# The gate's first average beside the expansion of the second batch, masked keys left out in attention, and four clears of semaphores

## What was changed

In the gate layer there are four buffers in place of two for the normalized input and for the primary half; VectorE runs four chunks ahead of TensorE; the first batch's average stands in VectorE's program between the two batches' chunks; the sigmoid reads the transposed gate and writes a new array in row order; and the loops are written out. In the attention, group `g` of a diagonal unit takes the keys short of the last 32 x `g`: the queries are dealt to the groups in falling order, in place of interleaved, and the mask and the last identity are permuted to match. A stage's semaphores are kept, and cleared together after each of the three first layers' groups of stages and at the end.

```diff
     def sem(self, name):
-        self.sems.append(self.nc.alloc_semaphore(name))
+        Place.made += 1
+        self.sems.append(self.nc.alloc_semaphore(f"{name}_{Place.made}"))
     def clear(self):
-        if self.sems:
-            with self.nc.Block() as block:
-                @block.gpsimd
-                def _(pool):
-                    for s in self.sems:
-                        pool.sem_clear(s)
-            for s in self.sems:
-                self.nc.release_semaphore(s)
+        Place.ended.extend(self.sems)
+        self.sems = []
+def clear_ended(nc):
+    with nc.Block() as block:
+        @block.gpsimd
+        def _(pool):
+            for s in Place.ended:
+                pool.sem_clear(s)
+    for s in Place.ended:
+        nc.release_semaphore(s)
+    Place.ended = []
...
# ema_gate: VectorE after
+                def normalize(t):
+                    if t >= RX:
+                        dve.wait_ge(expanded, t - RX + 1)
+                    dve.tensor_scalar(xn[t % RX][:, :], chunk(xt, t), ...).then_inc(xn_ready, 1)
+                def multiply(t):
+                    dve.wait_ge(sig_ready, t + 1)
+                    if t >= 2:
+                        dve.wait_ge(out_ready, t - 1)
+                    dve.tensor_tensor(prod[t % 2][:, :], chunk(prim, t), chunk(sig, t), ALU.mult).then_inc(prod_ready, 1)
+                def add(t):
+                    dve.wait_ge(out_ready, t + 1)
+                    dve.scalar_tensor_tensor(chunk(xt, t), pso[t % 2][:, :], wb("b_con", 0), chunk(xt, t),
+                                             ALU.add, ALU.add).then_inc(x_added, 1)
+                for t in range(RX):
+                    normalize(t)
                 link(dve.memset(decay[:, :, :], 0.9))
                 for b in range(B):
+                    for t in range(b * CB, (b + 1) * CB):
+                        dve.wait_ge(expanded, t + 1)
+                        dve.tensor_scalar(chunk(prim, t), psp[t % RX][:, :], ...).then_inc(prim_ready, 1)
+                        if t + RX < NC:
+                            normalize(t + RX)
+                    dve.wait_ge(gate_ready, (b + 1) * CB)
                     dve.tensor_tensor_scan(row, decay[:, :, :]..., row, 0.0, ALU.mult, ALU.add).then_inc(averaged, 1)
+                multiply(0)
+                for t in range(NC):
+                    if t + 1 < NC:
+                        multiply(t + 1)
+                    add(t)
# ScalarE after
+                for t in range(NC):
+                    act.wait_ge(averaged, t // CB + 1)
+                    act.activation(chunk(sig, t).rearrange("p (h w) -> p h w", w=WW), rows(t), ACT.Sigmoid).then_inc(sig_ready, 1)
...
# additive_attention
+            def reach(m, diagonal, g):
+                return m * P - (g * 32 if diagonal else 0)
-                                some = th[(x * QG + g) % TH][:, :, 0:m * P]
+                                some = th[(x * QG + g) % TH][:, :, 0:reach(m, diagonal, g)]
-                                        mm = pe.matmul(ps_s[k % 2][32 * j:32 * (j + 1), h:h + c], w2[:, g, :],
+                                        mm = pe.matmul(ps_s[k % 2][32 * j:32 * (j + 1), h:h + c], w2[:, QG - 1 - g, :],
-                            ins = dve.tensor_scalar(th[i % TH][:, j, 0:m * P], g_flat[:, bass.ds(key0 * P, m * P)],
-                                                    f_flat[:, bass.ds(tile * QB + (QG * j + g), 1)], None, ALU.add)
+                            ins = dve.tensor_scalar(th[i % TH][:, j, 0:keys], g_flat[:, bass.ds(key0 * P, keys)],
+                                                    f_flat[:, bass.ds(tile * QB + (QG * (QG - 1 - g) + j), 1)], None, ALU.add)
-                            ins = dve.tensor_tensor(et[k % 2][:, whole, :], ps_e[:, whole, :], cm("later"), ALU.mult)
+                            ins = dve.tensor_tensor(by_row(et[k % 2][:, whole, :]), by_row(ps_e[:, whole, :]),
+                                                    cm("later").rearrange("p (g j r) -> p j g r", j=QG, g=QG), ALU.mult)
-                                mm = pe.transpose(ps_x[s][:, j * P:(j + 1) * P], wn[s][:, j, :], cm("ident"))
+                                mm = pe.matmul(ps_x[s][:, j * P:(j + 1) * P], wn[s][:, j, :],
+                                               cm("ident").rearrange("p (j g r) -> p g j r", j=QG, g=QG),
+                                               start=True, stop=True)
```

More of the change, by code:

```diff
@@ L67, in sem @@
     def sem(self, name):
-        self.sems.append(self.nc.alloc_semaphore(name))
+        Place.made += 1
+        self.sems.append(self.nc.alloc_semaphore(f"{name}_{Place.made}"))
         return self.sems[-1]
     def clear(self):
-        if self.sems:
-            with self.nc.Block() as block:
-                @block.gpsimd
-                def _(pool):
-                    for s in self.sems:
-                        pool.sem_clear(s)
-            for s in self.sems:
-                self.nc.release_semaphore(s)
+        Place.ended.extend(self.sems)
+        self.sems = []
+    ended = []
+    made = 0
+def clear_ended(nc):
[7 more added lines that the diff above has]
+    Place.ended = []
 class Steps:
@@ L792, in ema_gate @@
 def ema_gate(nc, xt, cm, wb, gscale, gshift):
+    RX = 4
     with ExitStack() as ctx:
@@ L798, in ema_gate @@
         gate = p.sb("gate", [P, B, WW, HH])
+        sig = p.sb("gate_rows", [P, N])
         decay = p.sb("decay", [P, WW, HH])
         b01 = p.sb("b01", [P, 1])
-        xn = [p.sb(f"exn{s}", [P, CH]) for s in range(2)]
+        xn = [p.sb(f"exn{s}", [P, CH]) for s in range(RX)]
         prod = [p.sb(f"prod{s}", [P, CH]) for s in range(2)]
         psg = [p.ps(f"psg{s}", [P, CH]) for s in range(2)]
-        psp = [p.ps(f"psp{s}", [P, CH]) for s in range(2)]
+        psp = [p.ps(f"psp{s}", [P, CH]) for s in range(RX)]
         pso = [p.ps(f"epso{s}", [P, CH]) for s in range(2)]
@@ L815, in ema_gate, with chunk @@
         x_added = p.sem("e_x_added")
+        def chunk(tile, t):
+            return tile[:, t * CH:(t + 1) * CH]
         with nc.Block() as block:
@@ L819, in _ @@
                 link = Steps(dve, const_step)
+                def normalize(t):
+                    if t >= RX:
+                        dve.wait_ge(expanded, t - RX + 1)
+                    dve.tensor_scalar(xn[t % RX][:, :], chunk(xt, t), gscale[:, t // CB:t // CB + 1],
+                                      gshift[:, t // CB:t // CB + 1], ALU.mult, ALU.add).then_inc(xn_ready, 1)
+                def multiply(t):
[9 more added lines that the diff above has]
+                    normalize(t)
                 link(dve.tensor_scalar(b01[:, :], wb("b_exp", 1), 0.1, None, ALU.mult))
@@ L822, in _ @@
                 link(dve.memset(decay[:, :, 0:1], 0.0))
-                dve.sem_inc(expanded, FREE)
                 for b in range(B):
[L825 to L838, removed]
+                    for t in range(b * CB, (b + 1) * CB):
+                        dve.wait_ge(expanded, t + 1)
+                        dve.tensor_scalar(chunk(prim, t), psp[t % RX][:, :], wb("b_exp", 0), None,
+                                          ALU.add).then_inc(prim_ready, 1)
+                        if t + RX < NC:
+                            normalize(t + RX)
+                    dve.wait_ge(gate_ready, (b + 1) * CB)
                     row = gate[:, b].rearrange("p w h -> p (w h)")
@@ L841, in _ @@
                                            ALU.mult, ALU.add).then_inc(averaged, 1)
[L842 to L860, removed]
@@ L862, in _ @@
+                dve.wait_ge(prim_ready, NC)
+                multiply(0)
[3 more added lines that the diff above has]
+                    add(t)
             @block.tensor
             def _(pe):
[L864 to L882, removed]
+                for t in range(NC):
+                    pe.wait_ge(xn_ready, t + 1)
+                    if t >= 2:
+                        pe.wait_ge(gate_ready, t - 1)
+                    if t >= RX:
+                        pe.wait_ge(prim_ready, t - RX + 1)
+                    pe.matmul(psg[t % 2][:, :], wb("w_exp", P, P), xn[t % RX][:, :], start=True, stop=True)
+                    pe.matmul(psp[t % RX][:, :], wb("w_exp", 0, P), xn[t % RX][:, :], start=True, stop=True)\
+                        .then_inc(expanded, 1)
@@ L884, in _, with rows @@
+                for t in range(NC):
+                    pe.wait_ge(prod_ready, t + 1)
+                    if t >= 2:
+                        pe.wait_ge(x_added, t - 1)
+                    pe.matmul(pso[t % 2][:, :], wb("w_con", 0, P), prod[t % 2][:, :], start=True, stop=True)\
+                        .then_inc(out_ready, 1)
             @block.scalar
             def _(act):
+                def rows(t):
+                    return gate[:, t // CB, :, t % CB * ROWS:(t % CB + 1) * ROWS].rearrange("p w h -> p h w")
@@ L886, in _ @@
                 act.wait_ge(const_step, 1)
[L887 to L895, removed]
@@ L896, in _ @@
```

(32 more changed lines are left out.)

## The program it belongs to

```python
def _L1_conv_ref(x, W_exp, b_exp, W_con, b_con):            # x = group norm of the residual
    expanded = jnp.einsum('btnh,oh->btno', x, W_exp) + b_exp
    state_primary, state_gating = jnp.split(expanded, 2, axis=-1)
    gated_activation = jax.nn.sigmoid(_ema_scan(state_gating))   # s = 0.9 s + 0.1 x along t
    return jnp.einsum('btnh,oh->btno', state_primary * gated_activation, W_con) + b_con

def _L3_attn_ref(x, W1, b1, w2, b2):                        # x = layer norm of the residual, 4096 tokens a batch
    f = jnp.einsum('bih,ha->bia', x, W1[:h])                # a = 16
    g = jnp.einsum('bjh,ha->bja', x, W1[h:])
    t = jnp.tanh(f[:, :, None, :] + g[:, None, :, :] + b1)
    scores = jnp.einsum('bija,a->bij', t, w2[:, 0]) + b2[0]
    flag = jnp.tril(jnp.ones((n_seq, n_seq)), -1)           # only keys before the query count
    e = jnp.exp(scores) * flag
    w = e / (jnp.sum(e, axis=-1, keepdims=True) + 1e-10)
    return jnp.einsum('bij,bjh->bih', w, x)
```

## The kernel as it stood

| | before |
|---|---|
| median of 3 runs | 8548.43 us (8541.59 to 8554.0) |
| profiled execution, its own time | 8549.89 us |
| its span in the profile | 8548.0 us |
| PE busy | 7112.2 us (83%) |
| DVE busy | 6779.0 us (79%) |
| ACT busy | 5274.8 us (62%) |
| POOL busy | 3546.0 us (41%) |
| mean granted TensorE clock | 0.934 |

### Its profile

The page is one execution under the profiler, slowest core; times in us unless marked ns, Lnnn a source line. Parts: engine busy times, 40 slices in busy tenths (PEclk is TensorE's granted clock), DMA queues, the critical chain, the costliest instruction groups (busy, mean ns, idle before and its releaser), DMA issues. The chain is left out here.

```text
span 8548.0 us, 97854 instructions
## 1 busy us (share of the span) xinstructions
PE 7112.2 (83%) x27680; PEld 3573.9 (42%) x27680; DVE 6779.0 (79%) x8465; ACT 5274.8 (62%) x6742; POOL 3546.0 (41%) x1678
## 2 busy tenths in 40 slices
PE   6889988987999999996649999999766677777768
PEld 2333333332333333332327999999423222223234
DVE  6999999995999999995665656656488888888854
ACT  2555555553555555553334555555399999999954
POOL 2999999990999999991000000000000000000004
PEclk9999999998899999998879999999799999999979
DMA  1332333320333233330012332322100000000000
GB/s 69 107 104 104 107 107 108 107 91 18 107 107 104 103 107 109 107 107 10 0 56 44 52 53 53 53 52 48 44 1 1 1 1 1 1 1 1 1 0 20
DMA packets 223759, 484.11 MB, mean 57 GB/s; under 512 B 21784, under 2 KB 95768, under 8 KB 221600
## 3 DMA queue, kind: packets, MB, share of 16 engines
q1 hardware_dynamic: 223424, 480.13, 19.0%
HBM read 461.17 MB, written 18.87 MB: 56 GB/s over the span
## 5 line engine op out<-in xcount | busy, mean ns | idle before, releaser
L578 DVE TENSOR_TENSOR_SCAN h_b<-ps_da_b,state_b,dbx_b 128x512 f32<-128x512 f32 x2048 | 2479.7, 1264 | 16.5 <-PE ps_y_b L406 15.1
L614 POOL TENSOR_TENSOR h_b<-h_b,c_all_b 128x1024 f32<-128x1024 f32 x1024 | 2392.2, 2354 | 101.4 <-ACT state_b L476 100.9
L489 ACT ACTIVATE ps_da_b<-delta_b,neg_a_b 128x512 f32<-128x512 f32 x2048 | 1403.8, 690 | 1511.1 <-DVE h_b L578 1499.5
L406 PE MATMUL ps_y_b<-h_b,common_sb 128*128 128x512 f32 x4096 | 2115.1, 654 | 141.2 <-ACT y_b L481 129.3
L2260 POOL TENSOR_TENSOR gpart<-glate 128x256 f32<-128x256 f32 x64 | 46.3, 724 | 4543.5 <-ACT glate L2215 4541.1
L406 PEld LDWEIGHTS ps_y_b<-h_b,common_sb 128*128 128x128 f32 x4096 | 791.7, 205 | 1455.7 <-issue 1233.1
L1878 ACT ACTIVATE u_tok<-u_tok 128x4096 f32<-128x4096 f32 (+5 forms) x427 | 1300.1, 3115 | 15.1 <-DVE u_tok L1950 14.3
L1950 DVE TENSOR_SCALAR u_tok<-g_rep,f_bias 128x1024 f32<-128x1024 f32 (+7 forms) x1708 | 1009.5, 656 | 222.5 <-PE ps_s L1920 220.3
L1667 DVE TENSOR_TENSOR v_lo<-s_ps_v,v_hi 128x512 fp32r<-128x512 f32 x1024 | 692.8, 692 | 571.6 <-ACT v_hi L1638 568.6
L1638 ACT ACTIVATE v_hi<-s_ps_v 128x512 fp32r<-128x512 f32 x1024 | 612.9, 599 | 659.8 <-PE s_ps_v L1574 601.3
L1920 PE MATMUL ps_s<-u_tok,w 128*32 128x512 f32 (+3 forms) x6152 | 698.4, 568 | 385.0 <-ACT u_tok L1878 384.6
(11 more groups left out here) (334 smaller groups left out, 9510.6 us busy)
## 6 DMA issues: line engine op xcount, KB each, us to landing
c_all_b<-bc_rows SPq DMA_DIRECT2D x512, 512.0 KB, 3.6
b_all_b<-bc_rows SPq DMA_DIRECT2D x384, 256.0 KB, 3.4
phi_in<-phi_table SPq DMA_DIRECT2D x256, 256.0 KB, 4.7
spectrum<-x_spec SPq DMA_DIRECT2D x32, 256.0 KB, 4.5
spec_in<-spectrum SPq DMA_DIRECT2D x64, 128.0 KB, 2.7
xt<-in_x_cm_dram SPq DMA_DIRECT2D x4, 1024.0 KB, 8.0
x_spec<-in_m_plus_dram SPq DMA_DIRECT2D x4, 1024.0 KB, 7.3
x_spec<-in_m_minus_dram SPq DMA_DIRECT2D x4, 1024.0 KB, 10.3
```

The source lines that it names most:

```text
L406: pe.matmul(ps_y[:, half, :], cm("ident"), h[H_AT[n]][:, half, :], start=(n == 0), stop=(n == NS - 1)).then_inc(y_summed, 1)
L489: act.activation(da[half][:, :], delta[s][:, half, :], ACT.Exp, scale=neg_a[:, k, half, n:n + 1]).then_inc(da_ready, 1)
L578: dve.tensor_tensor_scan(h[r][:, half, order], da[half][:, order], dbx[n % NR][:, half, order], state[:, k % 2, half, n:n + 1], ALU.mult, ...
L614: pool.tensor_tensor(h[H_AT[n]][:, :, :], h[H_AT[n]][:, :, :], halves(c_all[n // NQ % NR][:, n % NQ, :], 2), ALU.mult).then_inc(hc_ready, 2)
```

## Timing with the edit

Faster: a run takes 0.83% less time than it did.

| | before | changed |
|---|---|---|
| median (4 runs each) | 8551.22 us (8541.59 to 8558.9) | 8481.49 us (8471.31 to 8484.8) |
| ratio, 95% interval | | 0.9917 (0.9900 to 0.9934) |
| profiled execution, its span | 8548.0 us | 8469.5 us |
| PE, DVE, ACT busy | 7112.2, 6779.0, 5274.8 us | 7071.9, 6744.0, 5242.5 us |
| mean granted TensorE clock | 0.934 | 0.938 |

The kernel is 0.83% faster, about 71 us by the ratio (56 to 86 us). The profiled execution of the changed kernel is the fastest of its four, so the two traces lie 78.5 us apart.

What follows compares the result with a forecast made beforehand. It took TensorE to pace the gate's expansion, VectorE its last loop, and ScalarE most diagonal attention units, with the selective scan unchanged: 8548 - 37 (gate) - 35 (attention) - 12 (clears) = 8464 us, 8440 to 8492 us in 8 of 10 cases.

Steps and rivals of the forecast that it cites:

- The side: Whole kernel: faster by over 0.2% with 0.94, within 0.2% with 0.03, slower with 0.03.
- the three sources: Whole kernel: savings of 37 us in the gate layer, 35 us in attention and 12 us in the clears.
- Gate, forecast 37 us: Gate layer: expansion, both averages, product and contraction fall from 108.3 to 71 us, 37 us less.
- its terms: Gate expansion: about 32 us at TensorE's pace with four buffers, 2 us to start, some 2 us waiting beside the first average.
- The first average beside the expansion: Gate layer: the 8.6 us average runs while TensorE expands four more chunks, about 7 us, so TensorE waits some 2 us.
- Attention, forecast 35 us: Diagonal units of attention, 623 us: less tanh work on ScalarE, 40 us in all, of which 35 us is taken.
- ScalarE's saving: Diagonal units: each of 64 loses 768 columns of tanh, 0.63 us a unit, 40 us in all.
- the allowance for it: Diagonal units of one to three blocks: held by VectorE, which saves less, so 35 us is taken in place of 40.
- the exponentials and the transposes stay: Attention: the off-diagonal units, the exponentials and the transposes stay as they are.
- Clears, forecast 12 us: Stage boundaries: the clears of single semaphores remain, only the blocks go: 29 x 0.4 us, 12 us.

## Review

### Why the prediction was right, and where its terms missed

The prediction was 8464 us, 84 us less than before, within 8440 to 8492 us. Measured were 8481.49 us, faster by 71 us by the ratio (56 to 86). The side, the range and the three sources held. The main cause is the gate layer: with its new form alone the kernel was 39 us faster (ratio 0.9954, 0.9938 to 0.9971). The masked keys alone gave 32 us (0.9963, 0.9949 to 0.9977), the gathered clears alone 10 us (0.9988, 0.9979 to 0.9998). The three add up to 81 us, 10 more than measured together, which their intervals allow.

- **Gate, forecast 37 us, 37.6 in the traces (107.1 to 69.5 us).** The forecast laid the layer out as one sequence, and its size was right, partly because small misses cancel: the expansion with the first average took 37.45 us, where its terms make 36, and the last loop 23.5 us in place of 25. It gave the gain in the expansion to the four buffers. The runs give it chiefly to the order of VectorE's work, chunk by chunk in place of pairs of chunks. With two buffers and VectorE's work in pairs again the layer took 22.3 us more; with two buffers alone, in the chunk-wise order, 5.6 us more. So with two buffers the order is worth 16.7 us. In pairs TensorE waits 1.30 us for an input in six of the eight pairs of the expansion, and VectorE waits 8.8 us in all for TensorE in the last loop, against 2.7 us. Pairs over four buffers were not tried, so how much the depth would have given without the order is open. The product over whole rows takes 0.68 us in place of 1.03, 16 x 0.35 = 5.6 us. The parts overlap, so they need not add up; some 10 us of the gain, written-out loops and first inputs ahead of the constants among it, were not tried singly.
- **The first average beside the expansion: a wait too small.** The forecast had TensorE expand for 7 us beside it and wait 2. A chunk took 1.7 us as forecast, but TensorE had begun the first of the four 1.4 us before the average, and behind it VectorE took a primary half (0.73 us) before it normalized the next input. So TensorE waited 4.2 us, and its next matmuls ran at the lower clock (up to 1.92 us a row in place of 1.02). With both averages behind the last chunk the layer took only 1.2 us more in one run, expansion and averages 1.9 us, both less than the 3.6 us by which the old layer differed between two traces. The overlap that the change is named after earns next to nothing here.
- **Attention, forecast 35 us, 29.7 in the traces.** ScalarE's saving was right: 41 us against 40. That the short units save less was right too, but the allowance for it was too small: ScalarE's idle time in the diagonal units grew from 35 to 44 us, and the units gave 32.3 us. The forecast laid it to VectorE alone. Its additions do have a fixed part: eight of 32 columns took 1.72 us, eight of 128 columns 1.66 us, 0.21 us each, against 0.35 us for 384 columns, so cutting the shortest ones saves nothing, and ScalarE's waits for them grew by 5.6 us. The other 4.3 us are waits for TensorE's scores. Of these, 3.2 us come from units of one block, where in three of seven rounds, before in one, the scores stood behind the 16 matmuls that weigh the unit before at the lower clock (3.5 to 3.6 us at 0.53 to 0.55, in place of 2.05 us at 1.00).
- **The failed step: "the exponentials and the transposes stay".** The last identity is now permuted, and its transposes became plain matmuls, 128 instructions in place of 64. The loop with them took 32.6 us in place of 30.0, so 2.6 us of the units' gain came back. The matmuls cost more than that, as a boundary beside the loop got shorter with the gathered clears: among kernels with gathered clears the loop took 32.6 us against 29.0, among those without 34.2 against 30.0, so 3.5 to 4.2 us.
- **Clears, forecast 12 us, about 10 measured (2 to 18).** The forecast that the clears remain and only blocks go fits: the gap after the scan layer grew from 1.2 to 9.7 us as 126 clears gathered there in place of 10. From that, (9.73 - 1.22) / 116 = 0.07 us for a clear. At the gate's entrance, with 6 clears and a block less, VectorE idled 0.53 us in place of 1.19, which leaves about 0.25 us for the block, where 0.4 was taken; 29 blocks are 7 us, an estimate. The rest of the 10 us lies within the scatter.
- **The 17 us between forecast and median.** Some 7 us lie between the forecast and the changed kernel's profiled execution (8471.31 us), most of them attention's; the other 10 between that and the median, as it was the fastest of its four (the others took 8480.9 to 8484.8 us). With the same code the scan layer ended at 3979.7, 3986.0 and 3990.6 us in three traces (before, gate alone, attention alone), and with gathered clears between 3967.8 and 3977.3 us in five. What makes the scan layer scatter by 10 us was not tried, and nothing is concluded from it; the interval of the ratio holds the 84 us.

The Trainium skill, in "VectorE: DVE Perf Modes", section "The TRN2 errata", says that operations which read from SBUF run slower than specified by a fixed cost per instruction, not by a factor. The short additions here agree that part of the cost is fixed (0.21 us for 32 and for 128 columns, 0.35 us for 384).

### What to carry to other kernels

Where two engines hand chunks to each other and neither is full, order the work chunk by chunk, one ahead, before hiding something longer beside it: here the order was worth 17 us with two buffers, and the hidden scan 1 to 2. Before trimming masked work, look which engines pace the short pieces: only where the trimmed engine sets the pace does the gain arrive in full. Gathering semaphore clears leaves their number as it is; by an estimate from this kernel's gaps it is worth about a quarter of a microsecond for each block that goes.

### What the runs showed of the hardware that was not expected

- TensorE's clock moves a loop that VectorE seems to pace: the old last loop, the same code, took 41.6 and 41.4 us at a granted clock of 0.64 and 38.7 us at 0.72. TensorE had stood still for 17 us before it each time. In the chunk-wise loop the granted clock was 0.88, and 0.92 in another run. The Trainium skill, in "TensorE: Matmul & The Clock Gate", section "What's actually happening", says that the gate is set by how busy the array has been recently; the trace agrees, since the denser loop is granted more (TensorE busy in 19.9 of 23.5 us, against 26.5 of 41.6), also where it had stood still for 17 us before the denser loop, with both averages last (0.92).
- A clear of one semaphore costs 0.07 us, in which all engines wait: the gap after the scan layer was 9.7 us with 126 clears and 1.2 us with 10.
- After TensorE had stood still for 4.2 us beside the first average, the granted clock was still 1.00, and fell only with the next matmuls: 0.66 in their first 1.7 us, 0.50 in the next 2.0 us. Three rows of matmuls ran slower for it.
- Additions on VectorE of 128 partitions took 0.21 us each in a run of eight, with 128 columns as with 32.
